# A graph-attention layer on one core: attention vectors through the matrix engine, x loaded ahead of the masks, and the last half's addend prepared aside

## The chip, the core and the metric

The kernel runs on one core of one Trainium2 chip. The core has a matrix engine (PE, with its weight loads shown apart as PEld), VectorE (DVE), ScalarE (ACT), GpSimd (POOL), and SyncE (SP), which here only issues transfers. Sixteen DMA engines serve all queues. The metric is the device time of one execution in microseconds; three executions of the kernel before gave a median of 1480.04 us (1478.04 to 1483.3).

## The reference, cut to what matters

There are 8 batches of 2048 nodes with 256 features, 4 heads of 64, and an adjacency of 0 and 1. Only type 1 occurs, so one attention vector per head and direction counts.

```python
h = jnp.einsum('bnd,hde->bhne', x, W)
e_src = jnp.einsum('bhne,hte->bhtn', h, a_src)
e_dst = jnp.einsum('bhne,hte->bhtn', h, a_dst)
weight = leaky_relu(mask * (e_src[..., :, None] + e_dst[..., None, :]), 0.01)
attention = softmax(where(adj == 0, -1e9, weight))
out = relu(attention @ h + bias) + h
out = (out - mean) / sqrt(var + 1e-6) * gamma + beta      # per head, 64 wide
x = layernorm(x + out)                                     # per row, 256 wide
```

## The kernel before, in words

The output rows are split into 16 halves (two per batch, 1024 rows each); a half has 4 units, one per head, and a unit has 4 quads, each 4 of the 16 blocks of 128 source nodes. So there are 64 units and NQ = 256 quads, numbered n; unit k has the quads 4k to 4k+3.

For each quad ACT writes the signs of the logits into `s` (`signs`, L400, four instructions of 1024 columns), DVE masks them into `gn` (`keep_signs`, L479, and `other_signs`, L484), and PE multiplies (`quad`, L715, 128 matmuls). The values that PE multiplies with are built per head and half batch: `scaled_values` on DVE (L574, L580), `high_values` on ACT (L409), `low_values` on DVE (L587). After a unit's last quad DVE divides and adds h, and normalises over the head with help from ACT (`squares`, L414) and POOL (`head_mean`, `head_scale`, L316 to L325); `gain` (L559) multiplies with gamma. Once the four heads of a half are done, POOL adds x into `att` with an accumulating transfer (`add_x`, L304) and then beta with another (`add_beta`, L311); DVE then takes row moments (`row_moments`, L565 and L569), POOL the row's power (`row_scale`, L331 and L333), DVE finishes the row (`finish_rows`, L594), and SP stores it (L252).

Ahead of the loop stands the start. SP loads W, the two attention vectors repeated over all partitions, the identity, and, with ACT's queue, x of batch 0 turned (`x0`, four chunks, which lie in the tile gn). POOL's queue issues seven mask loads (L300) at once. DVE multiplies W with the attention vectors and sums (L608 to L615), which gives 8 more columns of `wa`; PE then projects 16 tiles of x (`project`, L697) and ACT copies each out (`copy_h`, L367). From the first 8 tiles DVE cuts the logits (`make_logits`, L457), PE turns the row half (`turn_rows`, L702), DVE copies it (`copy_rows`, L498), SP stores it to memory and loads it back repeated over all partitions into `sbc` (`load_s`, L248). The first signs need `sbc`.

At the end stands a check of the inputs' ranges (L676 to L691), then POOL's reduction (L353, L355), and every engine reads the flag `viol_i` and leaves, or runs a general path, which does not run here.

The order on each engine is the order of the code: every engine has its own loop over n from 0 to NQ + 21, with fixed places by n, and semaphores between the engines. Transfers are issued by SP, ACT or POOL in their own program's order, so a wait on one of these engines also holds what stands behind it.

## Time and profile before

| | |
|---|---|
| median of three executions | 1480.04 us |
| the profiled execution's own time | 1479.69 us |
| its span | 1477.9 us |
| mean granted PE clock | 0.944 |
| DVE busy | 1342.3 us, 91% |
| ACT busy | 1253.1 us, 85% |
| PE busy | 1226.1 us, 83% |

The profile shows one execution. The span is what its engines and queues cover, the time is what the device reports; they lie 1.8 us apart. Busy shares are means over the span. A row of the timeline gives the start, the length, the engine and the line, and in brackets how long the engine was idle before it and what released it. The landing time of a transfer runs from its issue.

### The profile page before, as it was taken

What the parts mean: (1) busy time and instruction counts of PE and PEld (TensorE: products, weight loads), DVE (VectorE), ACT (ScalarE), POOL (GpSimd) and SP (SyncE); (2) the same over time, 40 slices, a digit from 0 to 9 for tenths busy, and PEclk for the clock granted to TensorE, in tenths of its full rate; (3) what the DMA queues carried; (4) which work ended last, traced back from release to release, by engine and by line L of the source; (5) the groups of instructions that cost most, each with busy time, mean ns of one, the idle gap of its engine ahead of it and who ended that gap; (6) DMA issues with size and microseconds to landing.
All of it is one profiled execution on the core that took longest, in us unless ns stands there. A gap on an engine that the chain in (4) does not pass through costs nothing.

```text
span 1477.9 us, 72959 instructions
## 1 busy us (share of the span) xinstructions
PE 1226.1 (83%) x33296; PEld 1184.8 (80%) x33296; DVE 1342.3 (91%) x2158; ACT 1253.1 (85%) x1393; POOL 487.1 (33%) x326
## 2 busy tenths in 40 slices
PE   2499988989799987989889897998879998988840
PEld 2399987889789887988888897988879888878830
DVE  1499999999999999999999999999999899999972
ACT  1699998999889997999979898799969999798900
POOL 1002233343334423343343433244324333433331
PEclk9799999999899998999999999999999999999975
DMA  9415464583755655485745737566554857452324
GB/s 156 75 58 83 69 100 74 109 129 76 104 108 96 133 77 82 94 138 96 112 81 103 116 75 103 106 108 124 87 62 105 129 90 112 79 82 53 74 59 86
DMA packets 113169, 140.50 MB, mean 95 GB/s; under 512 B 6224, under 2 KB 103632, under 8 KB 112848
## 3 DMA queue, kind: packets, MB, share of 16 engines
q0 software_dynamic: 67072, 67.12, 40.4%
q1 hardware_dynamic: 45232, 67.45, 13.7%
q8 instruction: 276, 4.52, 1.2%
q10 hardware_dynamic: 544, 1.05, 0.2%
q14 instruction: 45, 0.37, 0.1%
HBM read 219.09 MB, written 17.17 MB: 160 GB/s over the span
## 4 chain that ended last, share of the span: by engine, by line
PE 34%; DVE 32%; issue 15%; ACT 8%; DMA 5%; POOL 4%; SPq 0%; DVEq 0%; ACTq 0%; POOLq 0%
PE acc L715 29%; ACT s L400 6%; DVE gn L479 6%; DVE gn L484 6%; PE hp L697 5%; DMA att<-scratch_beta 4%; POOL s_head L322 2%; DVE vh L587 2%; DVE v L580 2%; DVE met_adj L492 2%; DVE s_head L551 2%; DVE att L594 2%; DVE bn_row L565 1%; DMA gn<-in_xT 1%; DVE hb L574 1%
## 5 line engine op out<-in xcount | busy, mean ns | idle before, releaser
L715 PEld LDWEIGHTS acc<-vh,gn 128*128 128x128 fp8e4 x32768 | 1100.7, 99 | 195.6 <-issue 177.7
L715 PE MATMUL acc<-vh,gn 128*128 128x65 f16 x32768 | 1116.1, 196 | 165.9 <-issue 121.9
L400 ACT ACTIVATE s<-sbc,lc 128x1024 int8<-128x1024 f32 x1024 | 1084.7, 1143 | 22.0 <-DVE gn L479 21.4
L479 DVE TENSOR_TENSOR gn<-s,m 128x2048 uint16<-128x2048 uint16 x256 | 311.4, 1216 | 11.5 <-ACT s L400 11.5
L484 DVE TENSOR_TENSOR gn<-gn,m 128x2048 uint16<-128x2048 uint16 x256 | 312.3, 1220 | 2.4
L316 POOL TENSOR_SCALAR m_head<-s_head 128x8 f32<-128x8 f32 x64 | 13.3, 207 | 831.5 <-DVE s_head L542 831.5
L322 POOL TENSOR_SCALAR s_head<-s_head 128x8 f32<-128x8 f32 x64 | 180.4, 2818 | 26.5 <-DVE s_head L551 26.5
L325 POOL TENSOR_TENSOR r_head<-s_head,exponent 128x8 f32<-128x8 f32 x64 | 145.2, 2269 | 5.3
L697 PE MATMUL hp<-wa,xT 128*128 128x264 f32 x448 | 127.6, 408 | 0.6 <-ACT hs L367 0.3
L367 ACT ACTIVATE hs<-hp 128x264 f32<-128x264 f32 x128 | 49.6, 387 | 71.0 <-PE hp L697 70.6
L580 DVE TENSOR_TENSOR v<-hb,er 128x520 f32<-128x520 f32 x128 | 84.0, 698 | 8.5
L587 DVE TENSOR_TENSOR vh<-v,vh 128x520 f16<-128x520 f32 x128 | 83.5, 693 | 8.8 <-ACT vh L409 8.7
L697 PEld LDWEIGHTS hp<-wa,xT 128*128 128x128 f32 x448 | 77.2, 193 | 8.2 <-issue 0.8
L414 ACT ACTIVATE sq<-att 128x512 f32<-128x512 f32 x64 | 40.1, 627 | 47.8 <-DVE att L546 47.7
L492 DVE TENSOR_TENSOR met_adj<-met_adj,m 128x2048 uint16<-128x2048 uint16 x64 | 77.9, 1217 | 0.0
L565 DVE BATCH_NORM_STATS2 bn_row<-att 128x6 f32<-128x256 f32 x128 | 44.7, 411 | 35.4 <-DMA att<-scratch_beta 35.4
L409 ACT ACTIVATE vh<-v 128x1040 f16<-128x1040 f32 x64 | 69.5, 1086 | 7.9 <-DVE v L580 7.9
L300 POOL DMA_DIRECT2D m<-in_adjT x64 | 69.5, 1088 | 0.9 <-POOLq L1167 0.8
L555 DVE TENSOR_TENSOR att<-att,r_head 128x512 f32<-128x512 f32 x64 | 43.9, 686 | 18.1 <-POOL r_head L325 18.1
L304 POOL DMA_DIRECT2D att<-in_x x16 | 26.1, 1633 | 91.4 <-DVE att L559 91.4
L594 DVE TENSOR_SCALAR att<-att,mv_row,r_row 128x256 f32<-128x256 f32 x128 | 43.9, 405 | 2.1 <-POOL r_row L333 2.1
L559 DVE TENSOR_TENSOR att<-att,gamma_bc 128x512 f32<-128x512 f32 x64 | 43.8, 684 | 0.1
(53 smaller groups left out, 581.6 us busy)
## 6 DMA issues: line engine op xcount, KB each, us to landing
m<-in_adjT POOLq DMA_DIRECT2D x64, 512.0 KB, 13.4
sbc<-scratch_rows SPq DMA_DIRECT2D x64, 512.0 KB, 5.3
att<-in_x POOLq DMA_DIRECT2D x16, 1024.0 KB, 9.8
att<-scratch_beta POOLq DMA_DIRECT2D x16, 1024.0 KB, 9.7
out<-att SPq DMA_DIRECT2D x16, 1024.0 KB, 5.1
xT<-in_xT SPq DMA_DIRECT2D x56, 256.0 KB, 3.1
gn<-in_xT ACTq DMA_DIRECT2D x2, 512.0 KB, 5.2
gn<-in_xT SPq DMA_DIRECT2D x2, 512.0 KB, 22.1
```

Of the source, the lines that this page charges most:

```text
L300: pool.dma_start(m8[:, r % 2, c * JQ:(c + 1) * JQ, :], adjT_d[r // 2, r % 2, c]).then_inc(m_in[r % 2][c], 16)
L322: pool.tensor_scalar(s_head[:, 1, :], s_head[:, 1, :], 1.0 / E, EPS_HEAD, ALU.mult, ALU.add)\
L325: pool.tensor_tensor(r_head[:], s_head[:, 1, :], exponent[:], ALU.pow).then_inc(r_step, 1)
L400: ins = act.activation(s8[:, n % S_SLOTS, j, :], sbc[:, k % SBC_SLOTS, :], ACT.Sign, bias=nd, scale=-1.0)
L479: dve.tensor_tensor(u16(gn[:, n % GN_SLOTS, 0, :, :]), u16(s8[:, n % S_SLOTS, :, :]), u16(mask_of(n)), ALU.bitwise_and).then_inc(and_made, 1)
L484: dve.tensor_tensor(u16(gn[:, n % GN_SLOTS, 1, :, :]), u16(gn[:, n % GN_SLOTS, 0, :, :]), u16(mask_of(n)), ALU.bitwise_xor).then_inc(xor_m ...
L492: dve.tensor_tensor(u16(met_adj[:]), u16(met_adj[:]), bits, ALU.bitwise_or).then_inc(m_checked, 1)
L580: dve.tensor_tensor(v32[:, :, f, :], hb[:], over_e(e, E1), ALU.mult).then_inc(v32_made, 1)
L587: ins = dve.tensor_tensor(v[:, :, f, 1, :], v32[:, :, f, :], v[:, :, f, 0, :], ALU.subtract)
L594: ins = dve.tensor_scalar(a, a, mv_row[:, t, 0:1], r_row[:, t:t + 1], ALU.subtract, ALU.mult)
L697: ins = pe.matmul(hp[:, parity, 0:HL], lhsT[:, k, :], wa[:, k, :], start=(k == 0), stop=(k == KD - 1))
L715: ins = pe.matmul(out[:, f * E1:(f + 1) * E1], mask, vh[:, h, j, f, part, :], start=(j == 0 and it % 3 == 0 and f == 0 and part == 0), sto ...
```

## The change

Five things are changed.

1. The products of W and the attention vectors come from PE: two small new inputs `wT` and `aT` (W and the vectors with the 64 features on the partitions) are loaded first, 8 small matmuls write 16 columns of PSUM, and DVE copies them into `wa`, one half negated.
2. Of x0, three chunks go by ACT's queue and one by SP's; bias goes by ACT's queue. POOL waits for all four chunks of x0 ahead of its first mask load. The loads of x for batch 1 (`load_x(8)`, `load_x(9)`) and the store of beta stand behind the row stores and row loads.
3. The first row half is turned behind tile 9 rather than 11. The first values are built between the tiles, and ACT's first `signs` stands ahead of the second `high_values` and of the four `square_h`, which now stand in the quads 2 to 5.
4. For the last half, x is loaded by SP into a free half of the mask tile (`load_last`, tile xb), POOL adds beta there (`beta_last`), and DVE adds the sum to each head behind `gain` (`add_last`). `add_x` and `add_beta` of that half are gone, and its `row_moments` waits for the four adds.
5. The check of the ranges stands in the loop (`check_all`), between the last `row_moments` and the last `finish_rows`.

```diff
+            def load_last():
+                sp.wait_ge(xor_made, NQ - 16)
+                sp.wait_ge(m_checked, U - H)
+                sp.dma_start(xb, x_t[:, 2 * B - 1, :, :]).then_inc(xb_in, 16)
...
+            sp.dma_start(aT[:], io["aT"]).then_inc(a_in, 16)
+            sp.dma_start(wT[:], io["wT"]).then_inc(a_in, 16)
...
-            for i, src in enumerate((io["a_src"], io["a_dst"])):
-                dst = w_att[:, i, :].rearrange("p (h e) -> p h e", h=H)
-                sp.dma_start(dst, src[:, 0, :].partition_broadcast(P)).then_inc(consts_in, 16)
...
+            load_x0(sp, 2)
...
-            load_x(8)
-            load_x(9)
-            sp.wait_ge(gamma_in, 48)
-            sp.dma_start(io["beta_rows"], beta_bc[:]).then_inc(beta_in, 16)
             store_rows(0)
             load_s(0)
             load_s(1)
             store_rows(1)
+            load_x(8)
+            load_x(9)
+            sp.wait_ge(gamma_in, 32)
+            sp.dma_start(io["beta_rows"], beta_bc[:]).then_inc(beta_in, 16)
...
+                if n == NQ - 12:
+                    load_last()
...
+            def beta_last():
+                pool.wait_ge(xb_in, 16)
+                src = io["beta_rows"].unsqueeze(1).to_broadcast([P, IT, D])
+                pool.dma_start(xb, src, accum_op=ALU.add).then_inc(xb_made, 16)
...
+            for c in range(4):
+                pool.wait_ge(x0_in[c], 16)
             for c in range(4):
                 load_mask(0, c)
...
-                if n % 16 == 11 and n >= 27:
+                if n % 16 == 11 and 27 <= n < NQ + 11:
                     add_x((n - 27) // 16)
-                if n % 16 == 14 and n >= 30:
+                if n % 16 == 14 and 30 <= n < NQ + 14:
                     add_beta((n - 30) // 16)
+                if n == NQ - 6:
+                    beta_last()
...
+            load_x0(act, 0)
+            load_x0(act, 1)
+            act.dma_start(bias_bc[:]...).then_inc(bias_in, 16)
+            load_x0(act, 3)
...
+            def add_last(k):
+                dve.wait_ge(norm_step, k + 1)
+                dve.wait_ge(xb_made, 16)
+                dve.tensor_tensor(att_of(k), att_of(k), xb[:, :, k % H * E:(k % H + 1) * E], ALU.add)\
+                    .then_inc(z_made, 1)
...
             def row_moments(r, t0, t1):
-                dve.wait_ge(beta_added[r % 2], (r // 2 + 1) * 16)
+                if r == 2 * B - 1:
+                    dve.wait_ge(z_made, H)
+                else:
+                    dve.wait_ge(beta_added[r % 2], (r // 2 + 1) * 16)
...
+            dve.wait_ge(wa_turned, 1)
+            dve.wait_ge(w_in, 16 * (KD + 1))
+            wa_ps = hp[:, 0, 0:4 * H].rearrange("p (k i h) -> p k i h", k=KD, i=2)
+            dve.tensor_copy(wa[:, :, D:D + H], wa_ps[:, :, 0, :])
+            dve.tensor_scalar(wa[:, :, D + H:HL], wa_ps[:, :, 1, :], -1.0, None, ALU.mult).then_inc(wa_done, 1)
...
+                if c == 3 and U - H <= k - 3 < U:
+                    add_last(k - 3)
...
+                if n == NQ + 18:
+                    check_all()
...
+            pe.wait_ge(a_in, 32)
+            for k in range(KD):
+                for h in range(H):
+                    out = hp[:, 0, k * 2 * H:(k + 1) * 2 * H].rearrange("p (i h) -> p i h", i=2)[:, :, h]
+                    ins = pe.matmul(out, wT[:, h, k * P:(k + 1) * P], aT[:, :, h], start=True, stop=True)
+            ins.then_inc(wa_turned, 1)
...
-                if t == 11:
+                if t == IT + 1:
```

ACT at the program's start, before: hs are the projected tiles copied out, er the exponentials, vh the high parts of the values, scrap_h the four squares for the range check, s the signs.

```order
L367 ACTIVATE hs<-hp 128x264 x14
L383 ACTIVATE er<-lc,ln_scale 128x32
L385 ACTIVATE er<-lc,ln_scale 128x32
L387 ACTIVATE er<-lc 128x32
L367 ACTIVATE hs<-hp 128x264 x2
L383 ACTIVATE er<-lc,ln_scale 128x32
L385 ACTIVATE er<-lc,ln_scale 128x32
L387 ACTIVATE er<-lc 128x32
L409 ACTIVATE vh<-v 128x16x65 x2
L373 ACTIVATE scrap_h,met_h<-hs 128x1024 x4
L400 ACTIVATE s<-sbc,lc 128x1024 x12
L409 ACTIVATE vh<-v 128x16x65
```

The same place of the changed kernel, from the end of the first exponentials on.

```order
L413 ACTIVATE er<-lc 128x32
L393 ACTIVATE hs<-hp 128x264 x4
L436 ACTIVATE vh<-v 128x16x65
L393 ACTIVATE hs<-hp 128x264 x3
L409 ACTIVATE er<-lc,ln_scale 128x32
L411 ACTIVATE er<-lc,ln_scale 128x32
L413 ACTIVATE er<-lc 128x32
L427 ACTIVATE s<-sbc,lc 128x1024 x4
L436 ACTIVATE vh<-v 128x16x65
L427 ACTIVATE s<-sbc,lc 128x1024 x8
L399 ACTIVATE scrap_h,met_h<-hs 128x1024
L436 ACTIVATE vh<-v 128x16x65
```

One piece of the values moved between the copies, the first four signs moved ahead of the other piece, and the squares stand one by one behind later signs.

POOL at the end of the loop, before: s_head, m_head and r_head are the moments of a head, and the two transfers add x and beta to the half before the last.

```order
L316 TENSOR_SCALAR m_head<-s_head 128x8
L322 TENSOR_SCALAR s_head<-s_head 128x8
L325 TENSOR_TENSOR r_head<-s_head,exponent 128x8
L304 DMA att<-in_x 128x8x256
L316 TENSOR_SCALAR m_head<-s_head 128x8
L322 TENSOR_SCALAR s_head<-s_head 128x8
L325 TENSOR_TENSOR r_head<-s_head,exponent 128x8
L311 DMA att<-scratch_beta 128x8x256
L316 TENSOR_SCALAR m_head<-s_head 128x8
```

The same place of the changed kernel; m is the mask tile, in which xb lies.

```order
L338 TENSOR_SCALAR m_head<-s_head 128x8
L344 TENSOR_SCALAR s_head<-s_head 128x8
L347 TENSOR_TENSOR r_head<-s_head,exponent 128x8
L333 DMA m<-scratch_beta 128x8x256
L321 DMA att<-in_x 128x8x256
L338 TENSOR_SCALAR m_head<-s_head 128x8
L344 TENSOR_SCALAR s_head<-s_head 128x8
L347 TENSOR_TENSOR r_head<-s_head,exponent 128x8
L328 DMA att<-scratch_beta 128x8x256
L338 TENSOR_SCALAR m_head<-s_head 128x8
```

One accumulating transfer was put ahead of the half's own two. Two others, of the last half, which stood behind (x and beta into att), are gone.

DVE at the program's end, before: bn_row and mv_row are the row moments, met_adj to broken the range check.

```order
L565 BN_STATS bn_row<-att 128x6 x4
L569 BN_AGGR mv_row<-bn_row 128x2 x4
L594 TENSOR_SCALAR att<-att,mv_row,r_row 128x256 x8
L676 TENSOR_TENSOR met_adj<-met_adj,bad_bits 128x1024
L679 TENSOR_SCALAR sbc<-met_adj 128x1024
L681 TENSOR_REDUCE worst<-sbc 128x1
L684 TENSOR_REDUCE worst<-met_exp 128x1
L684 TENSOR_REDUCE worst<-met_h 128x1
L684 TENSOR_REDUCE worst<-rden 128x1
L684 TENSOR_REDUCE worst<-met_exp 128x1
L689 TENSOR_SCALAR broken<-worst 128x1 x6
L691 TENSOR_REDUCE broken<-broken 128x1
```

The same place of the changed kernel.

```order
L627 BN_STATS bn_row<-att 128x6 x4
L631 BN_AGGR mv_row<-bn_row 128x2 x4
L606 TENSOR_TENSOR met_adj<-met_adj,bad_bits 128x1024
L609 TENSOR_SCALAR sbc<-met_adj 128x1024
L611 TENSOR_REDUCE worst<-sbc 128x1
L614 TENSOR_REDUCE worst<-met_exp 128x1
L614 TENSOR_REDUCE worst<-met_h 128x1
L614 TENSOR_REDUCE worst<-rden 128x1
L614 TENSOR_REDUCE worst<-met_exp 128x1
L619 TENSOR_SCALAR broken<-worst 128x1 x6
L656 TENSOR_SCALAR att<-att,mv_row,r_row 128x256 x8
L729 TENSOR_REDUCE broken<-broken 128x1
```

The range check moved from behind the eight instructions that finish the rows to ahead of them; its last reduction stayed behind.

## Rows read from the trace of the kernel before

**Rows 1.** Page, part 1: busy time, share of span, instructions.

```profile
PE 1226.1 (83%) x33296; PEld 1184.8 (80%) x33296; DVE 1342.3 (91%) x2158; ACT 1253.1 (85%) x1393; POOL 487.1 (33%) x326
```

**Rows 2.** Timeline to 45 us: start, length, engine, line, operation, [idle before <-releaser].

```profile
23.01 1.43 DVE L608 TENSOR_TENSOR att<-wa,att 128x256 f32<-128x256 f32 x4 [20.45 <-DMA ident<-in_eye]
...
27.00 13.91 PE L697 MATMUL hp<-wa,gn 128*128 128x264 f32 x48 [27.00 <-DMA gn<-in_xT]
...
40.06 0.39 ACT L367 ACTIVATE hs<-hp 128x264 f32<-128x264 f32 x1 [0.50 <-PE hp L697]
...
41.06 0.28 DVE L498 COPY srow<-acc 32x128 f32<-32x128 f32 x1 [2.55 <-PE acc L702]
```

**Rows 3.** Timeline, 45 to 67 us.

```profile
45.91 0.81 SPq L248 DMA_DIRECT2D sbc<-scratch_rows  x2
...
53.52 1.09 ACT L409 ACTIVATE vh<-v 128x1040 f16<-128x1040 f32 x1 [3.42 <-DVE v L580]
54.51 1.03 ACT L373 ACTIVATE scrap_h<-hs 128x1024 bf16<-128x1024 f32 x1
...
59.27 12.57 ACT L400 ACTIVATE s<-sbc,lc 128x1024 int8<-128x1024 f32 x12
63.55 1.23 DVE L479 TENSOR_TENSOR gn<-s,m 128x2048 uint16<-128x2048 uint16 x1 [7.59 <-ACT s L400]
```

**Rows 4.** DMA issues, 0 to 80 us: KB each, median us to landing.

```profile
m<-in_adjT POOLq DMA_DIRECT2D x7, 512.0 KB, 29.7
sbc<-scratch_rows SPq DMA_DIRECT2D x3, 512.0 KB, 6.5
gn<-in_xT ACTq DMA_DIRECT2D x2, 512.0 KB, 5.2
...
xT<-in_xT SPq DMA_DIRECT2D x3, 256.0 KB, 22.3
wa<-in_W SPq DMA_DIRECT2D x2, 128.0 KB, 6.4
```

**Rows 5.** Windows: span; PE, PEld, DVE, ACT, POOL busy; clock; DMA share; GB/s.

```profile
80.00:100.00 20.00, 19.66 (x512) 18.68 (x509) 17.89 (x20) 20.00 (x24) 0.00 (x0) 1.00 0.16 49
...
220.00:240.00 20.00, 13.26 (x317) 12.69 (x315) 19.83 (x41) 16.32 (x17) 7.81 (x6) 0.82 0.44 53
1442.00:1446.00 4.00, 0.00 (x0) 0.00 (x0) 0.00 (x0) 0.00 (x0) 0.00 (x0) 0.50 1.13 179
```

**Rows 6.** Timeline, 1388 to 1417 us.

```profile
1388.28 2.49 POOL L325 TENSOR_TENSOR r_head<-s_head,exponent 128x8 f32<-128x8 f32 x1
...
1395.02 1.61 POOL L304 DMA_DIRECT2D att<-in_x  x1 [4.24 <-DVE att L559]
...
1406.90 1.60 POOL L311 DMA_DIRECT2D att<-scratch_beta  x1
...
1416.62 1.41 DVE L565 BATCH_NORM_STATS2 bn_row<-att 128x6 f32<-128x256 f32 x4 [2.43 <-DMA att<-scratch_beta]
```

**Rows 7.** Timeline, 1437 to 1471 us.

```profile
1437.56 0.69 DVE L559 TENSOR_TENSOR att<-att,gamma_bc 128x512 f32<-128x512 f32 x1
...
1457.63 1.41 DVE L565 BATCH_NORM_STATS2 bn_row<-att 128x6 f32<-128x256 f32 x4 [19.38 <-DMA att<-scratch_beta]
...
1460.52 0.36 DVE L569 BATCH_NORM_AGGREGATE mv_row<-bn_row 128x2 f32<-128x6 f32 x4
...
1463.00 2.67 DVE L594 TENSOR_SCALAR att<-att,mv_row,r_row 128x256 f32<-128x256 f32 x8 [2.12 <-POOL r_row L333]
1465.59 1.22 DVE L676 TENSOR_TENSOR met_adj<-met_adj,bad_bits 128x1024 int32<-128x1024 int32 x1
...
1469.66 0.46 DVE L689 TENSOR_SCALAR broken<-worst 128x1 f32<-128x1 f32 x6
...
1470.89 0.19 POOL L355 CAST viol_i<-broken_all 128x1 int32<-128x1 f32 x1
```

**Rows 8.** Tile out, 1460 to 1478 us: the final store's landing.

```profile
DMA to landing us min/median/max: 4.5/4.5/4.5
```

124 lines of the change are left out of this document (63 added, 61 removed).

## The prediction, made before the changed kernel ran

> **What bounds the kernel now.** I read the page's busy times first [rows 1]: DVE is busy 91% of the span, ACT 85%, PE 83%. So the middle is shared work with DVE nearest to full, and nothing in the change takes work from it. The windows say who sets the pace early [rows 5]: from 80 to 100 us ACT is busy 20.00 of 20 us and DVE 17.89; from 220 to 240 DVE is busy 19.83 and ACT 16.32. ACT sets the time of the first two hundred microseconds, DVE that of the rest. The change therefore has to be weighed at both ends, so I went on to the timeline of the first 67 us and of the last 90.
>
> The start, in order [rows 2]: DVE begins the products for `wa` at 23.01, after 20.45 us of waiting for the identity's load; PE begins to project at 27.00; DVE copies the first turned row half at 41.06. Then [rows 3]: SP issues the loads of `sbc` at 45.91, ACT does its second high value at 53.52, the four squares from 54.51 on, its first sign at 59.27, and DVE's first masking is at 63.55. The small loads are slow because the seven mask loads were issued at the same time: they land up to 29.7 us (median) after issue, and the first x of batch 1 takes 22.3 us, while loads that got in ahead of them took 5.2 us (x0 on ACT's queue) and 6.4 us (W) [rows 4].
>
> The end [rows 7]: the last gamma product runs from 1437.56 to 1438.25, and DVE then stands 19.38 us until x and beta have been added by two transfers in a row. Its moments end at 1460.88, POOL's power frees it at 1463.00, rows are finished at 1465.67, the check runs to 1470.12, POOL's last piece ends at 1471.08.
>
> **Start: PE's beginning.** The change takes eight DVE instructions and the scale (23.01 to about 25.8) out, and replaces them with 8 small matmuls and two small copies. Neither is in the trace. The nearest row is the projection, 13.91 us for 48 records or 0.29 us each [rows 2], at 264 columns where the new ones have 2; 8 matmuls are then 0.5 to 3 us, and they run while the identity is still on its way. What decides is when W and the identity land. With no mask load until x0 is in, I take for all of them what the undisturbed ones took: 5.2 to 6.4 us after an issue at 1 to 3 us [rows 4], so about 9 us, and PE starts at 9.5. Bounds: 8 (everything like W) and 16 (the short rows of W and the identity cost more than that). Against 27.00 the gain is 17.5 us.
>
> **Start: to the first sign.** From PE's start to the row copy are 41.06 - 27.00 = 14.1 us [rows 2]. Turning behind tile 9 rather than 11 takes two tiles off, each 0.39 + 0.50 = 0.89 us by ACT's copy and its wait [rows 2]: 12.3 us, so 21.8. From the copy to the issue of the `sbc` loads are 45.91 - 41.06 = 4.85 us [rows 2, 3]: 26.6. These loads took 6.5 us [rows 4], the first two of them beside the masks, as they will now: 33.1, and the first sign at about 33.3 rather than 59.27. ACT is free by then: in the new order its second exponentials end near 29.5. That is 26.0 us earlier.
>
> **Start: what is given back.** ACT's work is not less. Before the first sign stood the second high value, 1.09 us, and the four squares, 59.27 - 54.51 = 4.76 us [rows 3]. Both now stand behind the first four signs. As ACT had no idle time until past 200 us [rows 5], every one of these 5.85 us delays the signs of quads 1 to 5 and all after them. So the start is worth 26.0 - 5.85 = 20.1 us. The two nearest ends are 26.0 (if ACT's extra work found gaps) and 13 (PE at 16).
>
> The loads put behind the row loads are x of batch 1 and the store of beta. They are issued near 30 us; at 22.3 us to land [rows 4] they would be there at 52, and PE wants the first behind quad 0, which starts near 43 (DVE's last low values and its first masking stand ahead) and takes about 6 us. Late by 3 us at most, and PE has that room while ACT sets the pace. Masks: the first goes out at 11 us; the middle one of seven took 29.7 us, so the fourth is in by about 41, and it is wanted by quad 3, near 55.
>
> **End: the wait that goes.** The 19.38 us wait [rows 7] goes. In its place DVE adds xb to four heads, at the 0.69 us of the gamma product, an instruction of the same shape [rows 7]. The fourth-last falls into DVE's 2.43 us of idle time at 1416.62 [rows 6]; the other three stand on the path through the last heads, 3 x 0.69 = 2.1 us. The bounds for one are 0 (where DVE would wait for POOL anyway) and 1.23 us, the masking instruction's length [rows 3], 0 to 3.7 together. The load of x into xb is issued about 90 us before the end and is covered by the quads.
>
> **End: POOL's queue.** `beta_last` goes out behind POOL's power at 1388.28 + 2.49 = 1390.8 [rows 6], and `add_x` of the half before the last at 1395.02, while it is still moving. One such transfer alone fills the engines: share 1.13 in 1442 to 1446 us, when nothing else ran [rows 5]. From issue to DVE's start, the last one took 1457.63 - 1448.58 = 9.05 us [rows 7]. In series the two land at 1399.8 and 1408.9; beside each other without loss the second lands at 1404.1. `add_beta` went out at 1406.90 [rows 6], held by POOL's own power, so it is 0 to 2.0 us late, and DVE's row moments with it: I take 1.0.
>
> The Trainium skill, page "DMA: Bandwidth & Descriptors", section "Issuing engines are not separate DMA queues", says that transfers issued by several engines end up on the same 16 DMA engines and only issue time is saved. By that rule moving x0 to ACT's queue is worth nothing in itself and the overlap costs the full 2.0 us; the end would then be 1.0 us worse than my sum.
>
> **End: the check's place.** Before, from the end of the moments (1460.88) to POOL's end (1471.08) were 10.2 us [rows 7]. The final store, issued at 1465.67, landed 4.5 us later [rows 8], at 1470.2, just covered. Now the check (1465.59 to 1470.12, 4.5 us) hides POOL's 2.1 us but delays the finish: 4.5 + 2.67 + 0.1, then the store's 4.5: 11.8 us [rows 7, 8]. POOL's reduction is done before that. The store becomes the last thing, and 1.6 us are lost. Bounds: 0 and 2.5.
>
> **Sum.** End: 19.38 - 2.1 - 1.0 - 1.6 = 14.7 us. Start: 20.1. Together 34.8. The profiled execution took 1479.69 us, 0.35 less than the median of the runs. 1479.69 - 34.8 = 1444.9; on the median's footing 1445.
>
> **Rivals.**
> (1) *The small loads stay slow.* PE starts at 16 rather than 9.5: W and the identity come in rows of 256 and 512 bytes, and before they took up to 20.45 us. For it: nobody showed them alone. Against: W itself took 6.4 us with masks already behind it. Time 1445 + 6.5 = 1451.5.
> (2) *`sbc` lands late.* The row loads now fall into the middle of the mask traffic, not its end. If they take 22.3 us as x of batch 1 did [rows 4], the first sign is at 48.9, the start is worth 10.4 - 5.85 = 4.5, and the time is 1461. Against it: x of batch 1 stood behind a backlog of its own queue, the `sbc` loads did not.
> The Trainium skill, page "DMA: Bandwidth & Descriptors", section "Queues, rings and completion order", says that each DMA engine takes turns between its queues packet by packet. By that rule the masks leave the `sbc` loads their share and this rival falls; the 6.5 us agree.
> (3) *Nothing is given back.* PE was busy 19.66 of 20 us from 80 to 100 [rows 5]; if it and not ACT sets the pace there, ACT's 5.85 us are hidden, and the time is 1439. Against it: ACT has no idle time at all in the same stretch.
> (4) *The masks come too late*, the case on the other side. Place: DVE's masking in quads 0 to 3, behind the waits for the four masks that now start 10 us later. Price: each microsecond that the fourth mask lands past 55 us. The kernel becomes slower when it lands past 55 + 34.8 = 90 us; at 100 us the time is 1490. Against it: that is 49 us more than the rows give.
>
> **How the numbers follow.** Forecast 0.62; (1) 0.13; (2) 0.12; (3) 0.10; (4) 0.03. The forecast's own width is the sum of its bounds: start -3 to +2, adds -2 to +1.6, POOL's queue +-1, check +-1.5, and about 3 us for a middle in which transfers meet other work at new phases: 1438 to 1452. With (1) and (3) inside and a part of (2) outside, the range is 1438 to 1457. Differences under 0.3% (4.4 us) cannot be told from none; (1) to (3) and the forecast all lie 18 us or more below. Slower 0.02, same 0.02, faster 0.96.
>
> **What would show it.** Right: PE's first projection at 8 to 11 us; `sbc` loads issued near 27 and the first sign near 33; ACT without idle time up to 200 us, with squares between the signs; at ACT's sign of quad 20, say, about 20 us gained, not 26; at the end no long DVE wait, four adds of 0.69 us, and the store landing last. Wrong: a first sign past 40 us; a wait of DVE for a mask; DVE waiting over 5 us for beta of the half before the last; or a sum over the middle (first to last masking) that has changed by more than 5 us beyond the 5.85.

## The result, and the profile after

The changed kernel takes 1456.41 us, the median of four executions (1451.64 to 1458.26), against 1480.64 us (1478.04 to 1483.3) for the kernel before: a ratio of 0.9843 with a 95% interval of 0.9822 to 0.9865, 24 us faster. The profiled execution took 1458.26 us, with a span of 1456.5 us where before had 1477.9: 21.4 us less. In a later set of runs the same kernel had a median of 1451.61 us; the experiments come back to that.

The page of the changed kernel, the busy times and the groups on which the rest turns (columns: busy time, mean ns of one, then idle time ahead of it and what ended most of it):

```profile
PE 1231.1 (85%) x33312; PEld 1188.1 (82%) x33312; DVE 1343.0 (92%) x2155; ACT 1252.1 (86%) x1393; POOL 478.7 (33%) x325
...
L753 PE MATMUL acc<-vh,gn 128*128 128x65 f16 x32768 | 1116.3, 196 | 174.9 <-issue 142.5
...
L735 PE MATMUL hp<-wa,xT 128*128 128x264 f32 x448 | 128.2, 408 | 4.8 <-issue 2.6
L393 ACT ACTIVATE hs<-hp 128x264 f32<-128x264 f32 x128 | 49.4, 386 | 86.5 <-PE hp L735 85.9
L649 DVE TENSOR_TENSOR vh<-v,vh 128x520 f16<-128x520 f32 x128 | 83.5, 693 | 27.0 <-ACT vh L436 27.0
```

The engines' work is what it was [rows 1]: DVE 1343.0 us busy against 1342.3, ACT 1252.1 against 1253.1, PE 1231.1 against 1226.1. The gain is idle time at the two ends. Three idle times grew: ACT stood 85.9 us for PE's projection where it had stood 71.0, DVE 27.0 us for ACT's high value at L649 where it had stood 8.8 (11 us of the 27.0 lie in the first 60 us, where they belong to the new order of the start), and PE's own "issue" idle time went from 121.9 to 142.5.

The start of the changed kernel, from its timeline; it answers to [rows 2] and [rows 3]:

```profile
8.49 3.57 PE L787 MATMUL hp<-aT,wT 64*128 64x2 f32 x16 [8.49 <-DMA wT<-in_wT]
...
12.39 12.27 PE L735 MATMUL hp<-wa,gn 128*128 128x264 f32 x40 [0.33 <-DVE wa L669]
13.91 5.55 POOL L317 DMA_DIRECT2D m<-in_adjT  x7 [13.46 <-DMA gn<-in_xT]
...
24.81 0.28 DVE L529 COPY srow<-acc 32x128 f32<-32x128 f32 x1 [0.78 <-PE acc L740]
...
29.89 0.81 SPq L261 DMA_DIRECT2D sbc<-scratch_rows  x2
...
37.73 4.26 ACT L427 ACTIVATE s<-sbc,lc 128x1024 int8<-128x1024 f32 x4 [6.03 <-DMA sbc<-scratch_rows]
...
44.24 1.22 DVE L510 TENSOR_TENSOR gn<-s,m 128x2048 uint16<-128x2048 uint16 x1
```

PE starts to project at 12.39 (before 27.00), the first row half is copied at 24.81 (41.06), the `sbc` loads go out at 29.89 (45.91), the first sign is at 37.73 (59.27) and the first masking at 44.24 (63.55). How that lead over the kernel before fares can be followed by DVE's masking at L510 (L479 before), one per quad; each entry is the start before less the start after, in us, from the two profiled executions:

| quad | 0 | 6 | 90 | 150 | 200 | 255 | end of span |
|---|---|---|---|---|---|---|---|
| changed kernel | 19.3 | 16.4 | 16.3 | 13.7 | 10.3 | 6.3 | 21.4 |
| the same kernel, later run | 19.8 | 16.9 | 16.8 | 17.9 | 15.3 | 15.6 | 32.9 |

So in the first profile the start is worth 16.4 us, the middle takes 10.1 of them away again, and from the last masking to the end of the span another 15.1 are won. In the second run the same instructions in the same order lost 1.3 us in the middle and won 17.3 behind it. The kernel before stands in this table with one execution, so each lead holds that execution's own share of chance too.

Where DVE stood in the middle (60 to 1395 us), as the waits of both kernels show it (columns: engine, line, what it waited for, us in total, times, longest); before:

```profile
DVE vh L587 <- ACT vh L409: 6.4, 9, 1.2
```

After:

```profile
DVE vh L649 <- ACT vh L436: 15.9, 12, 4.3
...
DVE att L561 <- DMA out<-att: 1.3, 1, 1.3
```

The wait at `low_values` for ACT's high value grew by 9.5 us; a wait of 1.3 us for an output store is new. Counted as the lead is, from quad 6 to quad 255, DVE's idle time grew by 9.4 us (46.2 to 55.6), 7.5 of it at this wait. The largest of the twelve, 4.3 us, ends at 1121.97. The timeline ahead of it:

```profile
1107.96 0.46 SPq L270 DMA_DIRECT2D out<-att  x1
...
1113.59 0.86 PE L753 MATMUL acc<-vh,gn 128*128 128x65 f16 x17 [2.58 <-issue]
...
1114.27 2.11 PE L735 MATMUL hp<-wa,xT 128*128 128x264 f32 x4
...
1116.41 0.39 ACT L393 ACTIVATE hs<-hp 128x264 f32<-128x264 f32 x1 [3.82 <-PE hp L735]
1116.70 4.25 ACT L427 ACTIVATE s<-sbc,lc 128x1024 int8<-128x1024 f32 x4
...
1120.86 1.07 ACT L436 ACTIVATE vh<-v 128x1040 f16<-128x1040 f32 x1
...
1121.97 1.31 DVE L649 TENSOR_TENSOR vh<-v,vh 128x520 f16<-128x520 f32 x2 [4.31 <-ACT vh L436]
```

And the same stretch by windows (span; busy time of PE, PEld, DVE, ACT, POOL; clock; DMA share; GB/s):

```profile
1098.00:1104.00 6.00, 6.00 (x168) 5.78 (x165) 4.65 (x7) 6.00 (x7) 4.60 (x4) 1.00 0.48 134
1104.00:1110.00 6.00, 6.00 (x168) 5.78 (x165) 5.83 (x9) 5.85 (x8) 0.00 (x0) 1.00 0.93 82
1110.00:1116.00 6.00, 3.42 (x53) 2.90 (x50) 5.58 (x10) 2.59 (x3) 0.00 (x0) 0.83 0.75 229
```

In the kernel before, the same work lies about 10 us later (two windows, then two rows of its timeline):

```profile
1116.00:1122.00 6.00, 6.00 (x150) 5.71 (x147) 5.83 (x8) 5.84 (x8) 4.34 (x3) 1.00 0.55 177
1122.00:1128.00 6.00, 4.37 (x125) 4.09 (x124) 5.97 (x10) 6.00 (x8) 0.00 (x0) 1.00 1.02 121
...
1117.91 0.98 SPq L252 DMA_DIRECT2D out<-att  x1
...
1127.97 0.40 PE L715 MATMUL acc<-vh,gn 128*128 128x65 f16 x7 [1.63 <-issue]
```

This is to be read backwards. DVE waits for the high value at 1120.86. ACT is late with it because its four signs began at 1116.70, and these stood behind the copy of a projected tile, for which ACT had waited 3.82 us. The projection began at 1114.27 and took 2.11 us where it takes 1.13, because the granted clock had fallen (mean 0.83 from 1110 to 1116; its two levels in the trace are 1.0 and 0.5, that is 2.4 and 1.2 GHz). And the clock had fallen behind a stop of 2.58 us in the middle of a quad's matmuls, for which the profile names no releaser, only "issue". While PE stood, a mask load, two loads of `xT` and an output store (issued at 1107.96, landed after 8.5 us) kept the DMA engines at a share of 0.93 and 0.75. The kernel before issued the same store at 1117.91, and PE stopped there too: 1.63 us, ahead of 1127.97, at a DMA share of 1.02. But its clock stayed at 1.00, the next projection took 1.13 us, and DVE had no wait. So what differs here is the length of the stop and the clock behind it, not that PE stopped beside a store. Only this one of the twelve waits was followed back like this.

The end of the changed kernel, which answers to [rows 6] and [rows 7]:

```profile
1384.39 1.60 POOL L333 DMA_DIRECT2D m<-scratch_beta  x1
...
1388.59 1.55 POOL L321 DMA_DIRECT2D att<-in_x  x1 [2.60 <-DVE att L590]
...
1399.22 9.78 PE L753 MATMUL acc<-vh,gn 128*128 128x65 f16 x255 [2.87 <-issue]
...
1400.57 1.58 POOL L328 DMA_DIRECT2D att<-scratch_beta  x1
...
1409.73 1.41 DVE L627 BATCH_NORM_STATS2 bn_row<-att 128x6 f32<-128x256 f32 x4 [1.15 <-DMA att<-scratch_beta]
1410.77 9.87 PE L753 MATMUL acc<-vh,gn 128*128 128x65 f16 x259 [1.77 <-issue]
...
1420.68 0.56 DVE L545 TENSOR_TENSOR u_sb<-acc,er 128x390 f32<-128x390 f32 x1 [3.15 <-PE acc L753]
...
1435.36 0.69 DVE L590 TENSOR_TENSOR att<-att,gamma_bc 128x512 f32<-128x512 f32 x1
1436.09 0.69 DVE L596 TENSOR_TENSOR att<-att,m 128x512 f32<-128x512 f32 x1
1436.81 1.41 DVE L627 BATCH_NORM_STATS2 bn_row<-att 128x6 f32<-128x256 f32 x4
...
1449.36 0.38 POOL L379 PARTITION_ALL_REDUCE broken_all<-broken  x1 [5.86 <-issue]
```

The wait of 19.38 us is gone: DVE goes from the last gain (1435.36) over the last add (1436.09, 0.69 us, as forecast) to the last row moments at 1436.81 without idle time. The last gain lies only 2.2 us ahead of before's, for DVE has a wait that it did not have: 3.15 us at 1420.68, for PE's last quad.

### The profile page after: what moved, and what is told of

It reads as the page before. It is cut to its first block, busy times and chain, and to the rows that moved or that the text cites. A ratio compares the mean times of both kernels' runs of the same rounds, so it can differ in the third digit from the quotient of the medians.

```text
span 1456.5 us, 73059 instructions
## 1 busy us (share of the span) xinstructions
PE 1231.1 (85%) x33312; PEld 1188.1 (82%) x33312; DVE 1343.0 (92%) x2155; ACT 1252.1 (86%) x1393; POOL 478.7 (33%) x325
## 3 DMA queue, kind: packets, MB, share of 16 engines
q8 instruction: 276, 4.52, 1.2%
## 4 chain that ended last, share of the span: by engine, by line
PE 52%; DVE 20%; issue 14%; ACT 8%; DMA 3%; POOL 2%; DVEq 0%; SPq 0%; ACTq 0%; POOLq 0%
PE acc L753 45%; ACT s L427 7%; PE hp L735 6%; DVE gn L515 4%; DVE gn L510 4%; POOL s_head L344 1%; DMA att<-scratch_beta 1%; DVE vh L649 1%; DVE v L642 1%; DVE met_adj L523 1%; DVE s_head L582 1%; DVE att L656 1%; POOL r_head L347 1%; DVE bn_row L627 1%; DVE att L568 1%
## 5 line engine op out<-in xcount | busy, mean ns | idle before, releaser
L753 PE MATMUL acc<-vh,gn 128*128 128x65 f16 x32768 | 1116.3, 196 | 174.9 <-issue 142.5
L510 DVE TENSOR_TENSOR gn<-s,m 128x2048 uint16<-128x2048 uint16 x256 | 311.3, 1216 | 5.1 <-ACT s L427 4.2
L344 POOL TENSOR_SCALAR s_head<-s_head 128x8 f32<-128x8 f32 x64 | 173.3, 2708 | 27.2 <-DVE s_head L582 27.2
L393 ACT ACTIVATE hs<-hp 128x264 f32<-128x264 f32 x128 | 49.4, 386 | 86.5 <-PE hp L735 85.9
L649 DVE TENSOR_TENSOR vh<-v,vh 128x520 f16<-128x520 f32 x128 | 83.5, 693 | 27.0 <-ACT vh L436 27.0
L735 PEld LDWEIGHTS hp<-wa,xT 128*128 128x128 f32 x448 | 77.2, 192 | 13.2 <-issue 6.0
L586 DVE TENSOR_TENSOR att<-att,r_head 128x512 f32<-128x512 f32 x64 | 43.9, 686 | 17.8 <-POOL r_head L347 17.7
L561 DVE SCALAR_TENSOR_TENSOR att<-u_sb,rden 128x512 f32<-128x512 f32 x64 | 43.8, 684 | 1.4 <-DMA out<-att 1.3
```

Of the source, the lines that this page charges most:

```text
L344: pool.tensor_scalar(s_head[:, 1, :], s_head[:, 1, :], 1.0 / E, EPS_HEAD, ALU.mult, ALU.add)\
L510: dve.tensor_tensor(u16(gn[:, n % GN_SLOTS, 0, :, :]), u16(s8[:, n % S_SLOTS, :, :]), u16(mask_of(n)), ALU.bitwise_and).then_inc(and_made, 1)
L649: ins = dve.tensor_tensor(v[:, :, f, 1, :], v32[:, :, f, :], v[:, :, f, 0, :], ALU.subtract)
L735: ins = pe.matmul(hp[:, parity, 0:HL], lhsT[:, k, :], wa[:, k, :], start=(k == 0), stop=(k == KD - 1))
L753: ins = pe.matmul(out[:, f * E1:(f + 1) * E1], mask, vh[:, h, j, f, part, :], start=(j == 0 and it % 3 == 0 and f == 0 and part == 0), sto ...
```

## The experiments

"Lead" is, as above, how much earlier than in the kernel before DVE's masking of a quad starts in the profiled execution; times are medians. Each set of kernels ran on one chip beside the kernel before.

**The changed kernel again** (`r1_after_again`), unaltered.

> The changed kernel once more, unaltered. Its profiled execution had 16.4 us in hand over before from the seventh quad to the middle and lost 10 us of that between quads 94 and 215, where PE stood inside quads with nothing to wait for. Theory A (chance: such stalls fall differently in each execution): the lead at quad 30 is again 16 to 17 us, the places and the size of the middle's loss differ, anywhere from 0 to 12 us, and the times spread over 1450 to 1459. Theory B (the change itself moves PE's stalls to a worse phase): the loss comes at the same quads (about 101, 201 and 207) and is again about 10 us.

Measured: 1451.61 us (1446.86 to 1457.33), ratio 0.9817 (0.9774 to 0.9861) against 1479.45. Lead 16.9 at quad 6, 16.8 at quad 90, 15.6 at quad 255, span 1445.0. The start's lead is a property of the kernel (16.4 and 16.9); the size of the loss in the middle is not, it was 10.1 in one execution and 1.3 in another. The wait of 3.15 us for PE's last quad was not there either, though POOL's three transfers stood just as close.

**The start alone** (`r2_start_only`) and **the end alone** (`r3_end_only`). The first is the changed kernel with the end of before, the second the kernel before with the changed end. The first against the changed kernel:

```diff
-                if n == NQ - 12:
-                    load_last()
-                if n == NQ - 6:
-                    beta_last()
-                if c == 3 and U - H <= k - 3 < U:
-                    add_last(k - 3)
-                if n == NQ + 18:
-                    check_all()
...
-                if r == 2 * B - 1:
-                    dve.wait_ge(z_made, H)
-                else:
-                    dve.wait_ge(beta_added[r % 2], (r // 2 + 1) * 16)
+                dve.wait_ge(beta_added[r % 2], (r // 2 + 1) * 16)
```

In the start alone `check_all()` then stands behind the loop, and `add_x` and `add_beta` run to the last half. The end alone has the same pieces in the kernel before, with + for -.

> Only the start of the change (small matmuls, x0 ahead of the masks, first rows early, first signs ahead of the squares); the end is as before. Lead at quad 30 about 16.4 us. Theory A: the middle keeps a part of it that differs from run to run, and the time is 1480 minus 6 to 16, 1464 to 1474, centre 1469. Theory B: 1480 minus 6 = 1474. If nothing in the middle were lost: 1464.

> Only the end of the change (x and beta of the last half prepared aside, the range check ahead of the last finish); the start is as before. Both theories: no lead at quad 30. If beta's extra transfer near quad 250 starves PE as it did in the changed kernel, DVE waits 2 to 4 us for PE's last quad, and the gain is 15 us: 1465. If the start's change was needed for that clash, 18 us: 1462.

Measured: start only 1463.64 us, ratio 0.9873 (0.9833 to 0.9913), 15.8 us gained; lead 16.5 at quad 6 and 3.6 at quad 255. End only 1463.03 us, ratio 0.9888 (0.9847 to 0.9928), 16.4 us gained; lead -1.0 at quad 6 and 2.6 at quad 255. Each part works alone, and 15.8 + 16.4 = 32.2 us is close to the whole kernel's 27.8 in the same set and not far from the 34.8 forecast. The profiled execution of the start alone lost 12.9 us in the middle, without any part of the new end, so such a loss does not need the end's transfers. But that execution took 1475.75 us and was the slowest of five (the others 1460.29 to 1466.5); by the median the start alone gained 15.8 us, nearly its whole lead of 16.5. The waits of DVE in that profiled execution, 60 to 1395 us:

```profile
DVE vh L642 <- ACT vh L432: 19.4, 17, 3.2
```

The end alone, where the middle lost nothing:

```profile
DVE vh L637 <- ACT vh L428: 3.6, 5, 1.2
```

19.4 us and 3.6 us at the same instruction as 15.9 and 6.4 above.

**Beta of the last half added earlier** (`r4_beta_early`), so that POOL's three transfers no longer meet.

```diff
-                if n == NQ - 12:
+                if n == NQ - 14:
                     load_last()
-                if n == NQ - 6:
+                if n == NQ - 10:
                     beta_last()
```

> The changed kernel with the last half's x loaded two quads earlier and beta added to it four quads earlier, so that this transfer does not run into the add of x for the half before the last. Theory C (the clash of two accumulating transfers holds up PE in quads 250 to 253 and lets its clock fall): no clock below full between quads 250 and 255, DVE waits less than 1 us for PE's last quad, 2 to 3 us faster than the changed kernel of the same call. Rival (PE's stalls there have another cause): the wait of 3.15 us for PE stays and the time is the same within 1 us.

Measured: 1452.7 us, ratio 0.9806 (0.9764 to 0.9848); no different from the 1451.61 beside it. Its end:

```profile
1410.83 9.89 PE L753 MATMUL acc<-vh,gn 128*128 128x65 f16 x259 [2.17 <-issue]
...
1420.76 0.56 DVE L545 TENSOR_TENSOR u_sb<-acc,er 128x390 f32<-128x390 f32 x1 [1.83 <-PE acc L753]
```

`add_x` now runs alone, and PE still stops 2.17 us ahead of the same group of matmuls and DVE waits 1.83 us for it. So PE is late there without the meeting of `beta_last` and `add_x`, too.

**Two masks first, the others behind `sbc`** (`r5_masks_split`).

```diff
-            for c in range(4):
+            for c in range(2):
+                load_mask(0, c)
+            pool.wait_ge(sbc_in[0], 16)
+            for c in range(2, 4):
                 load_mask(0, c)
```

> The changed kernel, but POOL issues only two mask loads ahead of the first row load (sbc) and the others once that has landed. In the changed kernel the row store took 4.8 us and the sbc load 7.8 us beside the masks, against 2.3 and 5.3 us undisturbed. Theory: the first sign comes 3 to 5 us earlier (33 to 35 rather than 37.7) and the lead over before at quad 6 is 19 to 21 us rather than 16.5. Rival: the masks held back are then waited for by DVE at quads 2 and 3, and the lead stays at 16.5 or falls.

Measured: 1442.8 us, ratio 0.9766 (0.973 to 0.9802) against 1477.72. The start:

```profile
27.30 0.81 SPq L261 DMA_DIRECT2D sbc<-scratch_rows  x2
...
31.29 4.26 ACT L430 ACTIVATE s<-sbc,lc 128x1024 int8<-128x1024 f32 x4
...
31.55 3.71 POOL L317 DMA_DIRECT2D m<-in_adjT  x5 [15.91 <-DMA sbc<-scratch_rows]
...
37.79 1.22 DVE L513 TENSOR_TENSOR gn<-s,m 128x2048 uint16<-128x2048 uint16 x1
```

The small transfers between the row copy and the first sign are what the masks delayed: the row store's way to the `sbc` issue is 2.7 us (24.63 to 27.30) instead of 4.8, `sbc` lands after 4.0 instead of 7.8. The first sign is 6.4 us earlier and the lead at quad 6 is 22.8 instead of 16.9. No mask came late: DVE's first masking follows its low values without idle time, and the lead is still 22.9 us at quad 30.

**The squares later** (`r6_squares_late`): batch 0's four squares in quads 9 to 21, batch 1's in quads 28 to 31, instead of in quads 2 to 5 and 9 to 21.

```diff
-                if 2 <= n < 6:
-                    square_h(n - 2)
...
-                        square_h((b + 1) * 4 + (m - 9) // 4)
+                        square_h((b + 1 if b else 0) * 4 + (m - 9) // 4)
+                    if b == 0 and m in (28, 29, 30, 31):
+                        square_h(4 + m - 28)
```

> The changed kernel, but ACT's four squares for batch 0 stand in quads 9 to 21 (where those for batch 1 stood) and those for batch 1 in quads 28 to 31. Theory (ACT sets the pace until past 200 us, so what stands behind the first signs is given back): the lead at quad 6 is 19.5 to 21.5, not 16.5, and at quad 26 it is the same 19.5 to 21.5. Rival (PE, busy 98% there, sets the pace): the lead stays near 16.5 to 18.

Measured: 1447.74 us, ratio 0.979 (0.9762 to 0.9817); lead 20.3 at quad 6 and 19.6 at quad 30. Four squares taken from in front of quad 6 give 3.4 us there, of the 4.76 us that they take [rows 3]. So ACT does set the pace in the first quads, and most of what stands in its way there is paid: the third rival (nothing is given back) falls.

**PE's instruction stream shifted** (`r7_pe_pad`): 112 tiny matmuls on a tile of ones, whose result nobody uses, ahead of PE's first wait.

```diff
             pe.wait_ge(consts_set, 3)
+            ones = hb[:, 0, 0:16].bitcast(F16)
+            for _ in range(112):
+                pe.matmul(hp[0:32, 1, 0:2], ones[:, 0:32], ones[:, 0:2], start=True, stop=True)
             pe.wait_ge(a_in, 32)
```

> The changed kernel with 112 tiny matmuls (32 by 2, on a tile of ones, result unused) on PE while it waits for its first load. With the start's 16 new pairs of weight load and matmul they shift PE's later code by 256 instructions, so that PE's stalls inside quads stand again at the matmuls where they stood before the change. In the four traces with the start's change these stalls sum to 127 to 136 us, in the two without it to 113 and 106. Theory D (where in a quad the stalls fall matters): the sum falls to 105 to 118 us and the time by 3 to 8 us against the changed kernel. Rival (the difference is chance or the new phase of the transfers): the sum stays above 124 us.

Measured: 1448.17 us, ratio 0.9798 (0.9761 to 0.9836). PE's stops inside quads (every time of over 0.5 us from the start of one matmul of a quad to the start of the next, added up from the trace) came to 124.6 us. That is 0.6 us above the rival's mark and inside the spread of the unpadded kernels with the new start and all transfers (117.8 to 135.7), so it doesn't show that the place of the stop in the quad matters. It does show what sets the place. The stop's place, as the number of matmuls of the quad that are done when PE stops:

| quad | 50 | 64 | 107 | 127 | 156 | 203 |
|---|---|---|---|---|---|---|
| kernel before | 47 | 25 | 83 | 31 | 34 | 83 |
| changed kernel | 31 | 9 | 67 | 15 | 18 | 67 |
| r7 | 47 | 25 | 83 | 31 | 34 | 83 |

The changed kernel has 16 more pairs of weight load and matmul at its start and stops 16 matmuls earlier, in all 53 quads in which both profiles have a stop. With 112 pairs more, 128 or 256 instructions in all, the stops stand where they stood in the kernel before, in all 63 quads in which both have one.

**Without the beta transfers** (`r8_no_beta`). The 15 accumulating transfers of beta are left out, so beta is missing from every half but the last; what PE, ACT and DVE compute is the same.

```diff
-                if n % 16 == 14 and 30 <= n < NQ + 14:
-                    add_beta((n - 30) // 16)
...
-                    dve.wait_ge(beta_added[r % 2], (r // 2 + 1) * 16)
+                    dve.wait_ge(x_added[r % 2], (r // 2 + 1) * 16)
```

> The changed kernel without the 15 accumulating transfers of beta (beta is left out of all halves but the last). Theory E (PE's stalls inside quads are its instruction fetches held up by data transfers: in the traces a quad's stall averages 0.87 to 0.94 us where the DMA share in the 3 us before is over 0.6, and 0.13 to 0.15 elsewhere): the stalls' sum falls by a fifth to a third, from about 131 to 90 to 110 us, PE's clock falls less often, and more of the start's lead reaches the end; the time falls by 5 to 12 us, of which 1 to 3 us are DVE's own waits for beta. Rival (the stalls have nothing to do with transfers): the sum stays at 127 to 136 us and only the waits for beta go, 1 to 3 us.

Measured: 1427.68 us, ratio 0.9653 (0.9625 to 0.968): 50.0 us under the kernel before, where the whole changed kernel was 27.8 under it. Lead 16.6 at quad 6 and 33.2 at quad 255. PE's group on its page:

```profile
L751 PE MATMUL acc<-vh,gn 128*128 128x65 f16 x32768 | 1106.1, 195 | 154.1 <-issue 90.1
```

Idle time by "issue" is 90.1 us instead of 139.3 to 142.5, PE's stops inside quads are 76.0 us instead of 131.0 to 135.7, and from 60 us to the last masking it spent 64.9 us at half clock instead of 85.3 and 90.7. Leaving a transfer out is enough to take over 40% off stops that no semaphore explains. The time fell by more than the 5 to 12 us expected, but less than the stops did, and 11.9 to 13.2 us of it are DVE's own waits for beta at `row_moments`, which go too, where 1 to 3 were expected. The sum at half clock by itself does not tell the loss in the middle: the kernel before had 102.3 us of it, more than either run of the changed kernel.

**Both moves together** (`r9_both_moves`): r5 and r6 in one kernel.

> The changed kernel with both moves of the last call: two masks only ahead of the first sbc load, and ACT's squares put back to quads 9 to 31. Each alone gave a lead of 22.8 and 20.3 us at quad 6 against 16.5. If the two are independent, the lead is 25.5 to 27 at quad 6 and 25 to 27 at quad 30, and the median is 1438 to 1442 against 1442.8 with the masks alone. Rival (with the squares gone PE or DVE sets the pace in the first quads): the lead falls back to 23 or 24 by quad 30 and the time is that of the masks alone.

Measured, over six executions: 1441.84 us, ratio 0.9726 (0.9694 to 0.9758) against 1481.77. Lead 26.8 at quad 6 and 23.2 at quad 255, span 1437.7. It beats the kernel before by 40 us; its interval lies below those of both runs of the changed kernel. Against r5 alone the 4.0 us at quad 6 are there (26.8 to 22.8); the gain over the kernel before is 39.9 us rather than 34.9, with intervals that overlap, and the span of the profiled execution is only 1.0 us shorter, for r9 lost 3.6 us in the middle and r5 won 1.2.

**`wT` and `aT` first on ACT's queue** (`r10_wT_first`), on top of r9.

```diff
-            sp.dma_start(aT[:], io["aT"]).then_inc(a_in, 16)
-            sp.dma_start(wT[:], io["wT"]).then_inc(a_in, 16)
...
+            act.dma_start(aT[:], io["aT"]).then_inc(a_in, 16)
+            act.dma_start(wT[:], io["wT"]).then_inc(a_in, 16)
             load_x0(act, 0)
```

> As r9_both_moves, but the small inputs of the attention vectors (aT and wT) go by ACT's queue, ahead of x0, instead of ahead of W on SP's queue. In the changed kernel PE's small matmuls began at 8.49 when wT had landed, took 3.57 us, and PE began to project at 12.39. If wT's landing sets PE's start, the projection begins 1 to 2.5 us earlier (10 to 11.4) and the lead grows by as much. Rival (W and the identity, or x0, are then what PE waits for): it begins at 12 or later.

Measured: 1445.52 us, ratio 0.9775 (0.9729 to 0.9822).

```profile
10.04 11.34 PE L738 MATMUL hp<-wa,gn 128*128 128x264 f32 x40 [0.33 <-DVE wa L672]
...
21.83 0.34 SPq L253 DMA_DIRECT2D scratch_rows<-srow  x1
...
27.12 0.81 SPq L261 DMA_DIRECT2D sbc<-scratch_rows  x2
...
31.18 4.26 ACT L428 ACTIVATE s<-sbc,lc 128x1024 int8<-128x1024 f32 x4 [2.76 <-DMA sbc<-scratch_rows]
```

PE starts 2.35 us earlier than in the changed kernel, so `wT`'s landing sets it. But the `sbc` loads go out at 27.12 (27.68 in r9) and the first sign is at 31.18 (31.50): 0.3 us arrive, and the lead at quad 6 is 27.1 against 26.8. The trace tells where the rest stays. The projection keeps its lead: the row store is issued at 21.83, against 24.90 in r9. The store then takes 5.3 us to land instead of 2.8. It lands at 27.10, and the second of the two mask loads in front at 27.28; in r9 these are 27.66 and 27.49, in r5 27.28 and 27.13. So in r9 and r5 the masks end soon after the store goes out, and in r10 the earlier store runs beside them all its way, as in the changed kernel, where it took 4.8 us. A kernel with fewer masks in front was not run.

**The check back behind the finish** (`r11_check_last`), in the otherwise unaltered changed kernel.

```diff
-                if n == NQ + 18:
-                    check_all()
...
+            check_all()
             dve.wait_ge(viol_step_dve, 13)
```

> The changed kernel with the range check moved back behind the last finish of the rows. The prediction charged 1.6 us for the check standing ahead. From the first of the last eight moment instructions to the span's end were about 17.7 us before and 17.1 after (the first of them starts 2.6 us ahead of the time used here: 1460.19 to 1477.9 and 1439.38 to 1456.5). Theory F: with the check ahead, POOL's preparation of its final reduction, 5.9 to 6.0 us after its last power in every trace with the check ahead, sets the end; with the check behind it is hidden, and the same 17.0 to 17.9 us come out, so the place of the check is worth under 0.7 us either way. Prediction's step: 1.6 us better, 15.5.

Measured: 1449.11 us, ratio 0.9781 (0.9743 to 0.9819). Its end:

```profile
1427.87 1.37 DVE L627 BATCH_NORM_STATS2 bn_row<-att 128x6 f32<-128x256 f32 x4
...
1429.92 1.66 POOL L355 TENSOR_TENSOR r_row<-v_row,exponent 128x8 f32<-128x8 f32 x1
...
1438.77 0.16 DVE L728 TENSOR_REDUCE broken<-broken 128x1 f32<-128x6 f32 x1
1439.06 0.38 POOL L379 PARTITION_ALL_REDUCE broken_all<-broken  x1 [7.48 <-DVE broken L728]
```

From the second group of moments (1427.87) to POOL's reduction at 1439.06 are 11.2 us; in the changed kernel it is 1438.41 to 1449.36, 11.0 us. POOL's power took 1.66 us here and 2.06 beside the check.

## Why the prediction was right and wrong

The forecast was 1445 us with its own width to 1452; the time is 1456.41, so 24.2 us were gained where 34.8 were forecast. (The bounds named for that width add up to 10.5 us below and 9.1 above, so 1434.5 to 1454 and not 1438 to 1452; the time lies outside both.) The signed parts, forecast and measured in the profiled execution:

| | forecast | measured |
|---|---|---|
| start, to quad 6 | 20.1 | 16.4 |
| middle, quads 6 to 255 | 0 (3 either way) | -10.1 |
| end | 14.7 | 15.1 |
| sum | 34.8 | 21.4 |

**The steps that failed: the middle as neutral, and the start's 20.1.** The start gave 16.2 to 16.9 us in every profile that has it unaltered; its terms follow below. The larger miss is the middle. That "nothing in the change takes work from it" is true, but that it is neutral does not follow. The middle has a cost that differs from one execution to the next: PE stops inside a quad, its clock falls to half, the next projection takes twice its time, ACT's copy, signs and high value shift, and DVE waits at `low_values`. I had read PE's share from two windows of 20 us [rows 5] and never asked what its "issue" idle time was (121.9 us before, the largest in its group), because PE was not the bound. These are the six profiled executions with the start as the change has it, by how long DVE waited for ACT at `low_values` between 60 and 1395 us:

| kernel | DVE's wait, us | lead lost from quad 6 to 255, us |
|---|---|---|
| before, for comparison | 6.4 | |
| r11 | 7.1 | 0.9 |
| r1 | 8.2 | 1.3 |
| r7 | 8.5 | 0.1 |
| r4 | 12.6 | 11.5 |
| changed kernel, first profile | 15.9 | 10.1 |
| start alone (r2) | 19.4 | 12.9 |

Three lose next to nothing and three lose 10 to 13 us. These are not two classes: of the four with a further altered start, r5 gained 1.2 us and r9, r10 and r6 lost 3.6, 5.1 and 6.2. Nor is the wait at `low_values` all of it: in r4, from quad 6 to quad 255, DVE waited 4.4 us more there than in the kernel before, but also 5.1 us for PE's quads and 3.9 for output stores, waits that the kernel before did not have. The profiles with a large loss are slow executions of their kernels: the changed kernel's first profile is the slowest of its four (1458.26), r2's and r4's are too, while its second is the fastest of its four (1446.86). With the end alone the middle gained 3.6 us. The step's "3 either way" should have been "1 gained to 13 lost", about 5 on average over these ten. So part of the miss is chance: the same kernel in its second set had a median of 1451.61, within the forecast's own width. The loss does not follow the sum of PE's stops (131.0 us in r1, which lost 1.3, and 126.5 in r2, which lost 12.9). What decides how much an execution loses stays open, and so does whether the new start makes the loss larger: the stops came to 117.8 to 135.7 us in the ten profiles with it, and to 113.4 and 105.6 in the two without.

**What stops PE.** PE's instructions arrive in blocks of 16 KB, and the stop is the wait for the next block. Four things show it. First, the stops shrink from 131.0 or more to 76.0 us when 15 transfers of 1 MB are left out (r8). Second, there is at most one stop in a quad; its place moves with the number of instructions ahead of it (r7 and the table there), and it comes back every 32 quads, that is every batch, until the last. Third, the page lists a queue of its own for the instructions:

```profile
q0 software_dynamic: 66032, 66.07, 40.6%
...
q8 instruction: 276, 4.52, 1.2%
```

276 packets of 4.52 MB are 16 KB each; 128 weight loads and 128 matmuls are a quad's, and there are 256 quads. Fourth, the trace has the start and the end of each of these packets. In the thirteen profiles together PE stops inside 996 quads, and every one of these stops ends 1.2 to 1.6 us after the end of a packet of this queue. Where PE passed the place without a stop, it came there at least 1.0 us after such an end.

The packet is late because it starts late, not because it is slow. It took about 1 us (0.88 to 1.4 for nine in ten). In the changed kernel it started, as a median, 3.5 us after PE had passed the place before it where the DMA share of the 3 us behind that place was over 0.6, and 1.2 us after it otherwise (3.4 and 1.2 in the kernel before). 3.5 + 1 + 1.4 us is more than the 5.3 us from one quad to the next, 1.2 + 1 + 1.4 is not. The stop at this place, quads without one counted in, averages 0.8 to 1.0 us over the twelve profiles with all transfers where the DMA share of the three microseconds ahead is over 0.6, and 0.1 to 0.2 elsewhere. What holds the packet back inside the DMA engines is not shown.

The Trainium skill, page "Runtime: NRT & Kernel Launch", section "Instruction fetch mechanics", says that an engine's instruction memory is refilled in blocks of 16 KiB, 256 instructions, through a DMA queue of the sequencer's own, and that crossing a boundary is mostly hidden. The block's size agrees with this trace. The crossing was hidden in most quads, but not in 74 of the 256 before and 80 of the 256 after, where PE stopped for over 0.5 us.

**Start: PE's beginning, 9.5 forecast, 12.39 measured.** The step had the path wrong: it let W and the identity decide and hid the small matmuls behind them. In the trace `wT` decides, and the matmuls stand behind it in a row. It went out at about 1.5 us and took 7.0 us (the step took 5.2 to 6.4 for all), and the 16 records of the 8 small matmuls took 3.57 us, 0.22 each, beyond my 0.5 to 3; together 2.9 us late. W had landed by then, 8.2 us after its issue. PE's start lay within the 8 to 16 that I gave as bounds, and the first rival (16 and later) did not happen.

**Start: to the first sign, 33.3 forecast, 37.73 measured.** PE's 2.9 us, and 1.5 more between the row copy and the sign: 29.89 - 24.81 = 5.1 us to the issue (4.85 forecast) and 7.8 us to landing (6.5 forecast). `sbc` did not take the 22.3 us of the second rival; but its share was not free: with the other masks held back it took 4.0 us (r5). The rule of the Trainium skill that I had set against this rival (page "DMA: Bandwidth & Descriptors", section "Queues, rings and completion order"), that each DMA engine takes turns between its queues packet by packet, agrees with this: the loads got a share, but not a whole one.

**Start: what is given back, 5.85 forecast.** 37.73 is 21.5 us ahead of before's 59.27 and the lead at quad 6 is 16.4: 5.1 given back. The term was near and its mechanism right, as r6 shows. The masks did not come late (the fourth rival), though POOL's first mask load went out at 13.91, not at 11.

**End: the sum was near, its parts were not.** The wait is gone and the adds cost 0.69 us each, as the step has it. The clash in POOL's queue was to make the row moments of the half before the last wait longer. They waited 1.15 us (at 1409.73), less than the 2.43 before [rows 6]; `add_beta` went out 11.98 us behind `add_x` (before 11.88), and its way to DVE's start was 9.2 us (9.7). The DMA share was 1.21 from 1388 to 1398 us. The rule of the Trainium skill that I had set against my sum (page "DMA: Bandwidth & Descriptors", section "Issuing engines are not separate DMA queues"), that what is issued side by side shares the same engines, agrees with that share; the 2.0 us on the row moments that I had drawn from it did not come. What the new end did bring, in this execution and not in the next, is the wait of 3.15 us for PE's last quad. Two stops of PE precede it, 2.87 and 1.77 us, with a mean clock of 0.58 from 1400 to 1404 and 0.61 from 1410 to 1414, and 255 matmuls took 9.78 us behind the first. In r1 the stops were 2.05 and 2.17 us, the 255 took 8.35, and DVE did not wait. The check's place was worth 1.6 us by my sum; from the start of the last of the eight moment instructions to the span's end are 17.7 us before (1460.19), 17.1 and 17.8 in the two runs of the changed kernel, and 17.9 with the check behind the finish: nothing that can be told from none. The step missed what POOL does behind its last power. With the check ahead of the finish, 5.86 us of "issue" pass on POOL before its reduction starts (1449.36), where before it waited for DVE's check (7.48 us, as in the last rows of r11) and had them for nothing. The final store did land after POOL's last piece, as the step has it (issued at 1447.2, landed 4.5 us later, against 1450.0). But the span's end does not hang on it: it stands 6.5 to 7.1 us behind the end of POOL's last piece in all four profiles, and 7.7 us behind the store's landing before, 4.8 after. From the last moments on, both orders are equally long.

**The range and the rivals.** 1438 to 1457 held the time by 0.6 us, but only through the width that the rivals lent it, and that is luck: none of them happened (the small loads were late by 2.9 us, not 6.5; `sbc` by 1.3 us, not 16; the give-back was real). The cause of the miss, a loss in the middle, was in no rival.

## What to carry to other kernels

A lead won at a kernel's start is kept only where the middle has no cost that changes from one execution to the next: before it is booked, look at the idle time that no semaphore explains on the engine with the longest program, at the DMA share around it, and at the packets of the instruction queue. Take more than one profile of a kernel before a loss of some microseconds is put down to it. Put the bulk loads behind the small loads on the critical chain, not only behind the first ones: that one wait gave 5.9 us more lead (22.8 against 16.9), where the whole change gained 24 to 28. And when a piece is moved off the end, ask for every engine what it had been doing for nothing behind it.
